# Parts of y and k in f16, y2 of two batches turned by transposing DMAs, and K and the eighth down product moved forward

### What is the reference?

```python
def _L0_attn_ref(x, Wq, bq, Wk, bk, Wv, bv, Wo, bo):     # 16 heads of 16
    Q = relu(proj(Wq, bq)) * decay;  K = relu(proj(Wk, bk)) * decay;  V = proj(Wv, bv)
    KV = einsum('bhnd,bhne->bhde', K, V);  Ksum = K.sum(axis=2)
    Z = 1.0 / (einsum('bhnd,bhd->bhn', Q, Ksum)[..., None] + 1e-6)
    out = einsum('bhnd,bhde->bhne', Q, KV) * Z           # heads are put side by side again
    return einsum('bnm,dm->bnd', out, Wo) + bo

def _L0_ffn_ref(x, W_up, W_gate, W_down):                # 1024 hidden columns
    wu, wg, wd = ternary_quant(W_up), ternary_quant(W_gate), ternary_quant(W_down)
    hidden = silu(einsum('bsd,ed->bse', x, wu)) * einsum('bsd,ed->bse', x, wg)
    return einsum('bse,de->bsd', hidden, wd)

x = x + _L0_attn_ref(_layernorm(x), ...)
x = x + _L0_ffn_ref(_layernorm(x), ...)
```

### What was edited?

`y_hi`, `y_lo`, `k_hi`, `k_lo` and the ones that sum K become f16 instead of fp32r (the four-byte type of the `_hi` and `_lo` parts before). For batches 1 and 2 (`by_dma`) y2 is no longer turned on TensorE: ScalarE and VectorE make f16 halves of it as it stands, and SP's queue turns them with four transposing DMAs of 128 x 512 into a y2T that is now double-buffered. `norm2` stands ahead of the last silu there. On TensorE K of the batch after and `down(7, b)` come ahead of the first up-gate, and the high products of up-gates 0 and 1 come ahead of their low ones. Evictions of K stand ahead of `finish` and `hidden(0)` on VectorE. Batches 0 and 3 are turned as before.

```diff
         shift1 = sb("shift1", [T])
         y = sb("y", [T, D])
-        y_hi = sb("y_hi", [T, D], F32R)
-        y_lo = sb("y_lo", [T, D], F32R)
+        y_hi = sb("y_hi", [T, D], F16)
+        y_lo = sb("y_lo", [T, D], F16)
         xT_hi = sb("xT_hi", [2, DH, SEQ], F32R)
         xT_lo = sb("xT_lo", [2, DH, SEQ], F32R)
         xb = sb("xb", [T, D])
         q = sb("q", [T, D])
         k = sb("k", [T, D])
-        k_hi = sb("k_hi", [T, D], F32R)
-        k_lo = sb("k_lo", [T, D], F32R)
+        k_hi = sb("k_hi", [T, D], F16)
+        k_lo = sb("k_lo", [T, D], F16)
         ksum = sb("ksum", [D])
...
         y2 = q_ksum
-        y2T_hi = sb("y2T_hi", [DH, SEQ], F16)
-        y2T_lo = sb("y2T_lo", [DH, SEQ], F16)
+        y2_hi = sb("y2_hi", [T, D], F16)
+        y2_lo = sb("y2_lo", [T, D], F16)
+        y2T_hi = sb("y2T_hi", [2, T, DH, P], F16)
+        y2T_lo = sb("y2T_lo", [2, T, DH, P], F16)
         silu = sb("silu", [2, SEQ])
...
         def proj_groups(b, t=T - 1):
             return t + 1 if b == 0 else T + 2 * (b - 1) + t // 2 + 1
+        def by_dma(b):
+            return 0 < b < LAST
+        def by_pe(b):
+            return 1 if b else 0
         def wait_hid_low(engine, e, b):
...
                 load_x(b, x_in[b - 1])
                 load_xt(b)
+            def turn_by_dma(b):
+                for done, src, dst, turned in ((s_y2_hi, y2_hi, y2T_hi, s_hi_turned), (s_y2_lo, y2_lo, y2T_lo, s_lo_turned)):
+                    for j in range(2):
+                        t = slice(2 * j, 2 * j + 2)
+                        sp.wait_ge(done, (b - 1) * 2 + j + 1)
+                        sp.dma_start_transpose(dst[:, b % 2, t].rearrange("p t h n -> p (t h) n"),
+                                               flat(src[:, t])).then_inc(turned, 16)
             for b in range(LAST):
+                if by_dma(b + 1):
+                    turn_by_dma(b + 1)
                 sp.wait_ge(s_out, b * 2 + 2)
...
             def high_of_y2T(b):
                 for h in range(DH):
-                    act.wait_ge(s_y2T, b * DH + h + 1)
-                    nc.scalar.mul(y2T_hi[:, h], y2T_ps(h, b)[:], ACT_SCALE).then_inc(s_y2T_hi, 1)
+                    act.wait_ge(s_y2T, by_pe(b) * DH + h + 1)
+                    nc.scalar.mul(y2T_hi[:, b % 2, :, h], y2T_ps(h, b)[:].rearrange("p (t n) -> p t n", n=P),
+                                  ACT_SCALE).then_inc(s_y2T_hi, 1)
+            def high_of_y2(b):
+                for j, done in enumerate((s_y2_dve, s_y2_act)):
+                    act.wait_ge(done, b + 1)
+                    nc.scalar.mul(y2_hi[:, 2 * j:2 * j + 2], y2[:, 2 * j:2 * j + 2], ACT_SCALE).then_inc(s_y2_hi, 1)
             def silu_of_up(e, b):
...
                 a = b + 1
                 if b:
-                    silu_of_up(0, b)
-                    high_of_hidden(0, b)
                     high_of_y(a)
                     high_of_k(0, a)
                     high_of_k(1, a)
+                    silu_of_up(0, b)
+                    high_of_hidden(0, b)
                     silu_of_up(1, b)
...
                 silu_of_up(6, b)
                 high_of_hidden(6, b)
-                silu_of_up(7, b)
-                norm2(a)
-                high_of_hidden(7, b)
-                high_of_y2T(a)
+                if by_dma(a):
+                    norm2(a)
+                    silu_of_up(7, b)
+                    high_of_y2(a)
+                    high_of_hidden(7, b)
+                else:
+                    silu_of_up(7, b)
+                    norm2(a)
+                    high_of_hidden(7, b)
+                    high_of_y2T(a)
             silu_of_up(0, LAST)
...
             def low_of_y2T(b):
                 for h in range(DH):
-                    dve.wait_ge(s_y2T_hi, b * DH + h + 1)
-                    nc.vector.scalar_tensor_tensor(y2T_lo[:, h], y2T_ps(h, b)[:], ACT_SCALE, y2T_hi[:, h],
-                                                   ALU.mult, ALU.subtract).then_inc(s_y2T_lo, 1)
+                    dve.wait_ge(s_y2T_hi, by_pe(b) * DH + h + 1)
+                    nc.vector.scalar_tensor_tensor(y2T_lo[:, b % 2, :, h], y2T_ps(h, b)[:].rearrange("p (t n) -> p t n", n=P),
+                                                   ACT_SCALE, y2T_hi[:, b % 2, :, h], ALU.mult, ALU.subtract).then_inc(s_y2T_lo, 1)
+            def low_of_y2(b):
+                for j in range(2):
+                    t = slice(2 * j, 2 * j + 2)
+                    dve.wait_ge(s_y2_hi, (b - 1) * 2 + j + 1)
+                    nc.vector.scalar_tensor_tensor(y2_lo[:, t], y2[:, t], ACT_SCALE, y2_hi[:, t],
+                                                   ALU.mult, ALU.subtract).then_inc(s_y2_lo, 1)
             def hidden(e, b):
...
                 a = b + 1
                 if b:
-                    hidden(0, b)
-                    finish(b - 1)
                     for t in range(T):
                         evict_k(t, a)
+                    finish(b - 1)
+                    hidden(0, b)
                     low_of_k(0, a)
...
                 norm2_var(a)
                 hidden(6, b)
-                low_of_hidden(b)
-                norm2(a)
-                hidden(7, b)
-                low_of_y2T(a)
+                if by_dma(a):
+                    norm2(a)
+                    low_of_hidden(b)
+                    hidden(7, b)
+                    low_of_y2(a)
+                else:
+                    low_of_hidden(b)
+                    norm2(a)
+                    hidden(7, b)
+                    low_of_y2T(a)
             hidden(0, LAST)
...
                         pe.wait_ge(s_q, j + 1)
                     else:
-                        pe.wait_ge(s_y2T_lo, (b - 1) * DH + j + 1)
+                        pe.wait_ge(s_mv2, b)
                     project_pair(j, ps, wk_hi, wk_lo, s_kps, b)
...
                     for d in range(DH):
                         if e == 0:
-                            pe.wait_ge(s_y2T_hi, b * DH + d + 1)
-                        mm(ps[e % 2][:], w[:, d, part(e, P)], y2T_hi[:, d], start=d == 0, stop=False)
+                            pe.wait_ge(s_y2T_hi, by_pe(b) * DH + d + 1)
+                        mm(ps[e % 2][:], w[:, d, part(e, P)], y2T_hi[:, b % 2, :, d], start=d == 0, stop=False)
                 def low(n):
                     w, ps, done = ways[n]
                     for d in range(DH):
                         if e == 0:
-                            pe.wait_ge(s_y2T_lo, b * DH + d + 1)
-                        last = mm(ps[e % 2][:], w[:, d, part(e, P)], y2T_lo[:, d], start=False, stop=d == DH - 1)
+                            pe.wait_ge(s_y2T_lo, by_pe(b) * DH + d + 1)
+                        last = mm(ps[e % 2][:], w[:, d, part(e, P)], y2T_lo[:, b % 2, :, d], start=False, stop=d == DH - 1)
                     last.then_inc(done, 1)
...
                         high(n)
                         low(n)
+            def first_two_up_gates(b):
+                ways = ((quT, up_ps, s_up), (qgT, gate_ps, s_gate))
+                pe.wait_ge(s_hi_turned, b * 32)
+                for e in range(2):
+                    for w, ps, _ in ways:
+                        for d in range(DH):
+                            mm(ps[e][:], w[:, d, part(e, P)], y2T_hi[:, b % 2, :, d], start=d == 0, stop=False)
+                pe.wait_ge(s_lo_turned, b * 32)
+                for e in range(2):
+                    for w, ps, done in ways:
+                        for d in range(DH):
+                            last = mm(ps[e][:], w[:, d, part(e, P)], y2T_lo[:, b % 2, :, d], start=False, stop=d == DH - 1)
+                        last.then_inc(done, 1)
             def down_tile(t, e):
...
             for b in range(LAST):
                 a = b + 1
-                up_gate(0, b)
-                if b:
-                    down(E - 1, b - 1)
-                    project_k(a)
-                up_gate(1, b)
+                if by_dma(b):
+                    first_two_up_gates(b)
+                else:
+                    up_gate(0, b)
+                    up_gate(1, b)
                 if b:
...
                 up_gate(7, b)
                 down(5, b)
-                turn_y2(a)
-                down(6, b)
+                if by_dma(a):
+                    down(6, b)
+                    project_k(a + 1)
+                    down(E - 1, b)
+                else:
+                    turn_y2(a)
+                    down(6, b)
             up_gate(0, LAST)
```

More of the change, by code:

```diff
@@ L88, in preln_block @@
         ones = sb("ones", [P])
-        ones_r = sb("ones_r", [P], F32R)
+        ones_r = sb("ones_r", [P], F16)
         warm = sb("warm", [512], F16)
@@ L196, in preln_block @@
         s_y2T, s_y2T_hi, s_y2T_lo = sem("y2T_ps"), sem("y2T_hi_done"), sem("y2T_lo_done")
+        s_y2_hi, s_y2_lo = sem("y2_hi_done"), sem("y2_lo_done")
+        s_hi_turned, s_lo_turned = sem("hi_turned_by_dma"), sem("lo_turned_by_dma")
         s_up, s_gate, s_silu, s_hid, s_hid_hi, s_hid_lo, s_down = (
```

(6 more changed lines are left out.)

### What does the profiler show before the change?

The page is one execution under the profiler, slowest core; times in us unless marked ns, Lnnn a source line. Parts: engine busy times, 40 slices in busy tenths (PEclk is TensorE's granted clock), DMA queues, the critical chain, the costliest instruction groups (busy, mean ns, idle before and its releaser), DMA issues.

```text
span 171.1 us, 2869 instructions
## 1 busy us (share of the span) xinstructions
PE 160.4 (94%) x1079; PEld 118.3 (69%) x1079; DVE 119.7 (70%) x252; ACT 94.8 (55%) x154; POOL 88.9 (52%) x102
## 2 busy tenths in 40 slices
PE   6998979999499899999999999999999999999991
PEld 2487968973377695788777686678976777556570
DVE  0477987978899777577699678487697585643263
ACT  3259878678633576664334586563325518454540
POOL 2267699787881496221943594224702851154500
PEclk9999999999999999999999999999999999999999
DMA  4999991000000000012000000030000000030003
GB/s 150 393 401 371 348 368 66 2 4 2 0 2 0 0 4 0 0 47 79 0 2 0 4 0 0 0 126 0 0 0 0 4 0 0 0 126 4 0 0 123
DMA packets 8478, 11.23 MB, mean 66 GB/s; under 512 B 400, under 2 KB 6800, under 8 KB 8464
## 3 DMA queue, kind: packets, MB, share of 16 engines
q1 hardware_dynamic: 7632, 9.97, 16.8%
q10 hardware_dynamic: 832, 1.08, 1.8%
HBM read 8.95 MB, written 2.10 MB: 65 GB/s over the span
## 4 chain that ended last, share of the span: by engine, by line
PE 75%; DVE 13%; POOL 5%; issue 3%; ACT 1%; DVEq 1%; POOLq 0%
PE up L1011 7%; PE down L1034 7%; PE gate L1018 7%; PE gate L1011 7%; PE up L1018 7%; PE down L1035 7%; PE bank_b L1060 3%; PE bank_a L974 2%; DVE q L606 2%; DVE hid L702 2%; POOL wd_raw L339 2%; PE bank_b L965 2%; DVE k_lo L612 1%; DVE qz_lo L656 1%; PE bank_a L887 1%
## 5 line engine op out<-in xcount | busy, mean ns | idle before, releaser
L346 POOL TENSOR_TENSOR hid_lo<-hid,hid_hi 128x512 f16<-128x512 f32 x27 | 32.1, 1191 | 57.6 <-ACT hid_hi L471 57.6
L702 DVE SCALAR_TENSOR_TENSOR hid<-silu,hid_scale,gate 128x512 f32<-128x512 f32 x31 | 23.1, 746 | 18.5 <-PE gate L1018 10.6
L471 ACT CAST hid_hi<-hid 128x512 f16<-128x512 f32 x31 | 19.2, 619 | 25.6 <-DVE hid L702 24.3
L1034 PE MATMUL down<-qdT,hid_hi 128*128 128x256 f16 x128 | 29.6, 273 | 2.5 <-DVE q L606 2.5
L465 ACT ACTIVATE silu<-up,up_scale 128x512 f32<-128x512 f32 x32 | 21.9, 685 | 16.8 <-PE up L1018 16.8
L1035 PE MATMUL down<-qdT,hid_lo 128*128 128x256 f16 x128 | 29.6, 272 | 0.0
L1011 PE MATMUL up<-y2T_hi,quT 128*128 128x512 f16 x64 | 19.3, 381 | 0.1
L1011 PE MATMUL gate<-y2T_hi,qgT 128*128 128x512 f16 x64 | 19.0, 379 | 0.0
L1018 PE MATMUL gate<-y2T_lo,qgT 128*128 128x512 f16 x64 | 19.0, 379 | 0.0
L1018 PE MATMUL up<-y2T_lo,quT 128*128 128x512 f16 x64 | 19.0, 379 | 0.0
L1034 PEld LDWEIGHTS down<-qdT,hid_hi 128*128 128x128 f16 x128 | 12.5, 98 | 6.4 <-issue 3.0
(11 more groups left out here) (245 smaller groups left out, 378.7 us busy)
## 6 DMA issues: line engine op xcount, KB each, us to landing
xt_raw<-in_xt_dram SPq DMA_DIRECT2D x3, 512.0 KB, 10.3
x_all<-in_x_dram SPq DMA_DIRECT2D x3, 512.0 KB, 9.7
out_dram<-x_all SPq DMA_DIRECT2D x3, 512.0 KB, 3.0
wu_raw<-in_w_up_dram SPq DMA_DIRECT2D x1, 1024.0 KB, 8.7
wg_raw<-in_w_gate_dram SPq DMA_DIRECT2D x1, 1024.0 KB, 10.7
wd_raw<-in_w_down_dram SPq DMA_DIRECT2D x1, 1024.0 KB, 13.0
x_all<-in_x_dram SPq DMA_DIRECT2D x2, 256.0 KB, 4.5
out_dram<-x_all SPq DMA_DIRECT2D x2, 256.0 KB, 2.2
```

What stands on the lines that cost most here:

```text
L346: nc.gpsimd.tensor_tensor(hid_lo[:, i], hid[:, i], hid_hi[:, i], ALU.subtract).then_inc(s_hid_lo, 1)
L471: nc.scalar.copy(hid_hi[:, e % HID_BUFS], hid[:, e % HID_BUFS]).then_inc(s_hid_hi, 1)
L702: nc.vector.scalar_tensor_tensor(hid[:, e % HID_BUFS], silu[:, e % 2], hid_scale[:], gate_ps[e % 2][:], ALU.mult, ALU.mult).then_inc(s_hid, 1)
L1034: mm(ps, hid_hi[:, e % HID_BUFS, tok], qdT[:, e], start=e == 0 and t % 2 == 0, stop=False, skip_group_check=True)
```

### How fast was the old version?

| | |
|---|---|
| median of three runs | 172.77 us |
| profiled execution, its own time | 172.87 us |
| its span in the trace | 171.1 us |
| TensorE (PE) busy | 160.4 us, 94% of the span |
| VectorE (DVE) busy | 119.7 us, 70% |
| ScalarE (ACT) busy | 94.8 us, 55% |
| GpSimd (POOL) busy | 88.9 us, 52% |
| chain that ended last | PE 75%, DVE 13%, POOL 5%, issue 3% |
| silu, L465, 32 instructions | 685 ns each |
| granted TensorE clock, mean | 0.998 of full speed |

### What was predicted before the run?

TensorE was taken to bound the kernel where the change acts. 172.8 us less 2.6 us of gain from transposes and f16 products, plus 1.0 us of waits for DMAs, gives 171.2 us, range 169.6 to 174.2.

### Faster or slower?

The kernel now needs 0.91% less time.

| | before | after |
|---|---|---|
| median | 172.94 us (6 runs) | 171.18 us (6 runs, 170.6 to 171.97) |
| ratio after to before | | 0.9909, 95% interval 0.9883 to 0.9935 |
| profiled execution, its own time | 172.87 us | 171.08 us |
| its span | 171.1 us | 169.3 us |

A forecast was written before the change was run, and what follows sets the result against it.

The forecast's parts named there:

- the forecast's terms: Whole kernel: 1.76 us from transposes and some 0.8 us from f16 products gained, 1.0 us of waits added.
- The step that failed: Batches 1 to 3: the f16 products lie on a full TensorE, so their some 0.8 us counts in the gain.
- The transposes: Batches 1 and 2: eight f32 transposes of y2 leave TensorE, 0.88 us a batch, 1.76 us in all.
- The wait for the DMAs: Two batch boundaries: TensorE waits about 0.5 us at each for the turned y2, 1.0 us in all.
- The last copy to f16: y2 path ahead of the transposing DMAs: silu and two f16 copies let the last high half go at about 107.9.
- The strongest case against: Both boundaries: transposing transfers take 1.5 us each in turn, low halves 2.5 us late, near 175 us; slower by over 0.5%: 0.22.
- The f16 products: Products reading k and y: about 0.008 us less each, 0.26 us a batch, some 0.8 us for three batches.
- moving K forward costs TensorE nothing: Batch boundaries: moving K and its evictions ahead adds no TensorE time.

### Why the prediction came out right

The forecast was 171.2 us, faster by about 0.9%; measured were 171.18 us and 0.91% (0.65 to 1.17). Two things made the kernel faster, about equally (0.60 and 0.50 us alone), and the forecast had named both: f16 products that follow each other more closely, and eight f32 transposes of y2 a batch that leave TensorE, while DMAs do the turning behind other work. That the number agreed to 0.02 us is luck. In the traces, start to start, the forecast's terms give 1.76 - 1.0 + 0.78 = 1.54 us, and TensorE's lead at the end was 1.77: 1.04 at the two boundaries, 1.20 in the stretches with f16 products, 0.23 that was there before them (0.19 of it before any changed product), less 0.70 that was lost again. The step that failed is this last one, and larger gains in the other terms paid for it.

- The transposes. Eight f32 transposes a batch took 0.88 us on a full TensorE, and turning y2 by DMA takes their place, behind K and the eighth down product. With TensorE turning y2 again in the same new order, the kernel took 173.61 us, 1.4% more than the changed kernel, and the two traces differ by 2.28 us: 1.76 us of transposes and 1.22 us in which K waits for its banks, less 0.90 us of waiting for DMAs, which makes 2.08; 0.20 us of it was not traced.
- The wait for the DMAs was put at 1.0 us for two boundaries. It was 0.9: leaving out the low half's DMAs shortened the two by 0.42 and 0.46 us, and the trace by 0.81. The size was close, but the path to it was guessed. The last copy to f16 was done 1.61 us after the start of the sixth down product (106.51 and 104.90 us), where the forecast had 2.2 (107.9 against 105.69 in the trace before). And it put no price on four DMAs in one queue; they followed each other at 1.31 us. So the high half came in time, and only the last of the four, in the low half, was waited for.
- The strongest case against had the DMAs follow each other at 1.5 us and ended near 175 us. That spacing was close, and its price was too high: by an estimate from the measured 1.31 us, the last of four would land 3 x 0.19 = 0.57 us later at each boundary, which gives about 172.3 us.
- The two boundaries gained 1.04 us and not 1.76 - 1.0 = 0.76. The smaller wait is 0.12 us of the difference; the rest was not traced.
- The f16 products were sized at 0.26 us a batch, 0.78 in all. With f16 alone the three stretches that hold them were 0.37, 0.35 and 0.34 us shorter, and in the changed kernel 0.33, 0.44 and 0.43 us, 1.20 us in all. The products started 0.109 us apart instead of 0.120; the forecast had taken 0.11 and 0.118.
- The step that failed: that all of this lies on a full TensorE and reaches the end. In batch 2 VectorE's chain from q_ksum to `qz_lo` sets when Wo can be folded, and TensorE waited 0.9 us for it instead of 0.3; its lead fell from 1.39 to 0.79 us. The chain starts when up-gate 2 is done, so the 0.35 us that the f16 products save behind up-gate 2 did not count, and a small VectorE step on it, `var`, took 0.49 us instead of 0.17 beside a GpSimd instruction, which made q_ksum 0.73 us early instead of 1.04. With f16 alone the kernel took 172.31 us, 0.60 us less (0.3 to 0.9), and the stretch from Q to the fold was as long as before in batch 2 (16.84 us, 16.87 before) while it was 0.35 us shorter in batch 3.
- Right, but only together with the DMAs: that moving K forward costs TensorE nothing. With y2 turned on TensorE the new order makes K wait 0.64 and 0.58 us, and the kernel is 0.5% slower than before (ratio 1.0051). With K put behind the up-gates again but turning by DMA, it took 182.44 us. The transfer and the order are one change; f16 is another. The turning and order without f16 took 172.13 us, 0.50 us less than before.

How the gain of 1.57 us divides exactly between the two stays open: alone they gave 0.60 and 0.50 us with intervals of 0.3 to 0.9 and 0.1 to 0.9 us.

### What carries over to other kernels?

When work leaves the busiest engine for a DMA, add up the whole new path (producer's copy, issue of each DMA in its queue, landing) and set it against the independent work that can be moved in front of the consumer. Here 2.8 us of K in front made the difference between 171.2 and 182.4 us: about 3 us at each of the two boundaries, and the rest because the other engines' orders were laid out for an early K. Moving work forward needs its buffers to be free as well, and the engine that drains it gets its order changed too. And a lead on the busiest engine counts only up to the next place where another engine's chain sets the time, so look for the wait that grows after the change.

### What did the runs show of the hardware?

- A transposing DMA of 128 x 512 in f16 held SP for 1.20 to 1.27 us, and the data landed 2.5 us after its issue began. A plain 256 KB store, of twice the bytes, held SP for 0.37 us and landed in 2.2 us. Four transposing ones in one queue took 6.4 us (106.0 to 112.4). The Trainium skill, in "Advanced Engine Details and Errata", section "X-Bar Transpose (TRN2)", says that transposing DMAs are as fast as regular ones. At this size the trace does not bear that out: one took longer than a plain one of twice the bytes, and the queue's 1.3 us for each is what counted.
- Products of 128 x 256 with f16 operands start 0.109 us apart, with fp32r 0.118 to 0.120 us; the weight load takes 98 ns instead of about 190 ns.
- A VectorE step on 128 x 4 elements took 0.17 us, or 0.31 to 0.63 us where it met GpSimd's `hid_lo`, and then ended 0.02 to 0.03 us behind that one. In the changed kernel this cost 0.3 us on a VectorE chain of 8.7 us.
- The granted clock was 0.71 from 113 to 118 us in the kernel with K behind, with 0.50, the lower of its two levels (1.2 and 2.4 GHz), from 116 to 118. TensorE had waited there for 1.8 us, up to 113.95; after the same wait at the boundary before, up to 71.48, the clock stayed at 1.00. In three other profiled executions it was 0.65 to 0.71 from 44 to 48 us. TensorE had just waited 2.5 us for its first down product, but so it had in the four where the clock stayed at 1.00. What decides stays open. In two of the three the stretch from the first to the second down product, with the same f16 products, took 7.77 us instead of 6.10.
